# Graph attention and a top-2 mixture of experts: expert tiles made of two halves of 256 rows, and an fp16 cast moved from VectorE to ScalarE

## The chip, the core and the metric

One core of a Trainium2 chip runs the whole kernel. Its engines work side by side, each through its own program in order: PE (TensorE, matrix products), DVE (VectorE), ACT (ScalarE), POOL (GpSimd) and SP (SyncE, which here only issues DMA transfers). They wait for each other through semaphores. The metric is the device time of one execution in microseconds (us), the median of several runs.

## The reference

The input x is 128 x 128 tokens of 128 features; adj is a 128 x 128 graph. There are 8 experts with a hidden width of 512.

```python
# x + GNN(layernorm(x)), then x + FFN(layernorm(x))
Wh = einsum('bnf,fo->bno', h, W)
e = leaky_relu((Wh @ a1)[:, :, None] + (Wh @ a2)[:, None, :], 0.2)
e = where((adj > 0) | eye(N), e, -inf)
h_prime = elu(softmax(e) @ Wh)
...
probs = softmax(xt @ Wr + br); top_p, top_idx = top_k(probs, 2)
weights = top_p / top_p.sum(-1, keepdims=True)
xe = xn * ln_g + ln_b                       # for each expert
y = gelu(xe @ W1 + b1) @ W2 + b2            # for each expert
out = sum over the two chosen experts of weights * y
```

The 16,384 tokens give 32,768 pairs of a token and an expert.

## The kernel before

The program is written out by hand, engine by engine, with semaphores; nothing reorders it. It has three stages and a bridge.

**First stage** (`phase_a`): 32 groups of 4 x 128 tokens pass through a software pipeline of steps s. In one step each engine works on several groups at different depths: layer norm, graph attention, second norm and routing. Every second step (k odd, `routes`) also routes the 8 blocks of the last two groups: DVE picks the two experts (`picks`), PE counts the rank of each pair with small matmuls, DVE turns the ranks into row numbers (`places`). These are called routing steps below, the others plain steps. For a group g, ACT writes the normalized rows `xn` in step g+1 (L535); DVE casts them to fp16 (`hi`, L765) and writes the rest `lo` = xn - hi (L771) in step g+3, both into `row_out`, a ring of four groups. POOL then writes the rows to `rows_d` in DRAM with 8 indirect DMAs for each group (L461), each row to a place in the region of its expert. The ACT program of a step ends with the copy of `hT` (L543), in routing steps followed by a small exponential (L546); the next step begins with the softmax exponentials (L486), which wait for DVE's `nmx`.

**Bridge**: DVE turns the counts of rows into tables (L853 to L871): for each tile its first row and its expert. SP fills the rows behind each expert's end with empty ones (L372, L374), waits for all scatters, and loads the first tiles.

**Second stage** (`phase_b`): 71 tiles (`NT`) of 512 rows (`TP`), each of one expert. An expert's last tile may be filled with empty rows. For each tile: SP loads the routing data `meta_in` (L385) and the rows, transposed by the DMA, into `rT` (L387), four tiles ahead; PE makes the up product (L1067 to L1069: four chunks of the hidden width, each three matmuls over 512 rows), ACT the gelu and an fp16 copy (L564, L568, two halves), DVE the low fp16 part (L903); PE makes the down product (L1082: 48 matmuls over 128 columns); DVE adds the bias and applies the weight (L914, L917) and computes the indices (L891 to L896); POOL scatters the result with 4 indirect DMAs of 128 rows (L471) to `y_d`, rows that belong to no pair being dropped. Buffers are a ring of four (`RB`, `YB`): DVE's L891 of tile t waits until the scatters of tile t-4 have landed. In PE's program the up product of tile t+1 stands ahead of the down product of tile t. The weights are addressed through the expert's number in a register; PE's sequencer works out an address for each block of weights.

**Third stage**: SP reads `y_d` back, DVE adds it to x, and ACT issues the stores.

## Time and profile before

| | |
|---|---|
| median of 3 runs | 893.66 us (893.43 to 895.0) |
| the profiled execution | 889.18 us, its span 887.1 us |
| loading x, first steps | to about 77 us |
| first stage, two steps | about 22 us |
| last scatter of rows to first matmul of the experts | 414.4 to 422.2 us |
| second stage, first up product to last scatter | 422.2 to 816.5 us |
| third stage | 817.7 to 887.1 us |
| busy over the span: PE, DVE, ACT, POOL | 75%, 77%, 62%, 63% |

How to read it: busy shares are averages over stages that have different limits, so each stage is read by itself. PE's matmuls are pipelined: a record is longer than the distance to the next one, and the distance is what counts. For POOL every scatter shows some 1 us of work and, before it, 0.30 us in which it waits for nothing that the profile shows ("issue"). SP's rows are DMA issues.

### The profile page before, as it was taken

The numbers are of one execution on the slowest core, as the hardware profiler recorded it, in microseconds if no ns is written. First come the engines' busy times: TensorE is split into PE (matmuls) and PEld (weight loads), VectorE is DVE, ScalarE is ACT, GpSimd is POOL, SyncE is SP. The second block draws the span as 40 slices with busy tenths as digits, with TensorE's granted clock in tenths as the row PEclk, the third lists the DMA queues.
The fourth block names the chain that finished last, engine by engine and source line by source line (L and its number), as shares of the span: only waits on it lengthen the run. The fifth ranks groups of instructions, "written<-read, shape, count | busy, mean of one in ns | idle before, by whom it ended". The sixth has DMA issues, their size and how long they took to land.

```text
span 887.1 us, 20738 instructions
## 1 busy us (share of the span) xinstructions
PE 668.9 (75%) x5958; PEld 499.6 (56%) x5959; DVE 679.0 (77%) x2336; ACT 549.2 (62%) x1023; POOL 555.2 (63%) x564
## 2 busy tenths in 40 slices
PE   2777777777777776583999999999999999992000
PEld 2566666666666665420577777777777777771000
DVE  5798898989898989864577777777777777771890
ACT  3777676767676766422677777777777777770000
POOL 1007777777777777775277777777777777776000
PEclk9998888888888888555899999999999999996555
DMA  6744111111111111117354544444444454431999
GB/s 193 207 135 121 51 50 50 50 50 48 50 50 54 46 53 50 53 53 164 60 93 99 101 90 98 99 89 101 98 99 91 98 105 98 91 88 42 423 407 284
DMA packets 176418, 94.91 MB, mean 107 GB/s; under 512 B 123080, under 2 KB 164957, under 8 KB 174320
## 3 DMA queue, kind: packets, MB, share of 16 engines
q1 hardware_dynamic: 142448, 51.82, 24.7%
q0 software_dynamic: 17280, 34.13, 12.3%
q10 hardware_dynamic: 16640, 8.39, 3.2%
q8 instruction: 20, 0.33, 0.2%
q14 instruction: 30, 0.25, 0.1%
HBM read 30.76 MB, written 46.74 MB: 87 GB/s over the span
## 4 chain that ended last, share of the span: by engine, by line
issue 26%; POOL 23%; DVE 14%; DMA 11%; PE 11%; ACT 10%; SPq 2%; POOLq 1%; ACTq 0%; DVEq 0%
POOL y_d L471 20%; DMA x<-in_x_dram 7%; ACT arena L535 4%; ACT arena L524 4%; PE ps L1017 3%; POOL rows_d L461 3%; DMA w2l<-y_d 3%; PE ps L951 2%; PE ps L972 1%; DVE st L628 1%; PE ps L974 1%; DVE x L797 1%; DVE row_out L771 1%; DVE x L925 1%; DVE x L927 1%
## 5 line engine op out<-in xcount | busy, mean ns | idle before, releaser
L471 POOL DMA_INDIRECT y_d<-w_stage,y_idx x284 | 292.6, 1030 | 108.5 <-issue 108.2
L461 POOL DMA_INDIRECT rows_d<-row_out,idx x256 | 256.7, 1003 | 113.4 <-issue 91.5
L564 ACT ACTIVATE arena<-ps 128x1024 f32<-128x1024 f32 x142 | 145.0, 1021 | 93.0 <-PE ps L1069 93.0
L1082 PE MATMUL ps<-w2h,arena 128*128 x2272 | 200.2, 220 | 2.0 <-DVE arena L903 2.0
L1082 PE MATMUL ps<-w2l,arena 128*128 x1136 | 196.0, 220 | 0.0
L1082 PEld LDWEIGHTS ps<-w2h,arena 128*128 128x128 f16 x2272 | 177.4, 98 | 19.4 <-issue 2.9
L903 DVE TENSOR_TENSOR arena<-arena 128x1024 f16<-128x1024 f32 x142 | 168.2, 1221 | 12.3 <-ACT arena L568 12.2
L568 ACT CAST arena<-arena 128x1024 f16<-128x1024 f32 x142 | 148.5, 1046 | 8.3
L951 PE MATMUL ps<-ident,arena 128*128 128x128 f32 x384 | 76.0, 332 | 72.6 <-ACT arena L524 38.9
L1067 PE MATMUL ps<-w_stage,w1h 128*128 128x512 f16 x284 | 108.5, 382 | 16.0 <-DMA w_stage<-rows_d 14.6
L1082 PEld LDWEIGHTS ps<-w2l,arena 128*128 128x128 f16 x1136 | 111.5, 98 | 0.1
L1068 PE MATMUL ps<-w_stage,w1h 128*128 128x512 f16 x284 | 108.4, 382 | 0.0
L1069 PE MATMUL ps<-w_stage,w1l 128*128 128x512 f16 x284 | 108.4, 382 | 0.0
L951 PEld LDWEIGHTS ps<-ident,arena 128*128 128x128 f32 x384 | 51.8, 167 | 88.3 <-ACT arena L535 36.9
L486 ACT ACTIVATE arena<-arena,nmx 128x128 f32<-128x128 f32 x128 | 49.8, 391 | 61.3 <-DVE nmx L740 61.3
L891 DVE SCALAR_TENSOR_TENSOR y_idx<-meta_in,code 128x4 int32<-128x4 f32 x71 | 15.9, 224 | 84.7 <-DMA y_d<-w_stage,y_idx 74.1
L524 ACT ACTIVATE arena<-x,nbias,rinv 128x128 f32<-128x128 f32 x128 | 52.7, 485 | 12.6 <-DVE nbias L802 12.5
L535 ACT ACTIVATE arena<-x,nbias,rinv 128x128 f32<-128x128 f32 x128 | 52.4, 482 | 9.2 <-DVE nbias L802 9.2
L1067 PEld LDWEIGHTS ps<-w_stage,w1h 128*128 x284 | 28.0, 98 | 43.0 <-issue 18.2
L974 PEld LDWEIGHTS ps<-wa_rep,arena 128*128 128x128 f32 x256 | 41.0, 227 | 19.8 <-issue 19.8
L917 DVE TENSOR_TENSOR w_stage<-w_stage,w_sel 128x512 f32<-128x512 f32 x71 | 49.1, 692 | 2.5
L914 DVE SCALAR_TENSOR_TENSOR w_stage<-b_rep,ps 128x512 f32<-128x512 f32 x71 | 48.2, 679 | 3.4 <-PE ps L1082 3.4
(169 smaller groups left out, 1122.6 us busy)
## 6 DMA issues: line engine op xcount, KB each, us to landing
x<-in_x_dram SPq DMA_DIRECT2D x16, 512.0 KB, 3.8
out_dram<-x ACTq DMA_DIRECT2D x16, 512.0 KB, 6.1
y_d<-w_stage,y_idx POOLq DMA_INDIRECT x284
w_stage<-in_L_ffn_W_dram SPq DMA_DIRECT2D x16, 256.0 KB, 5.6
rows_d<-row_out,idx POOLq DMA_INDIRECT x256, 2.3
w1h<-y_d SPq DMA_DIRECT2D x4, 1024.0 KB, 7.7
w1l<-y_d SPq DMA_DIRECT2D x4, 1024.0 KB, 7.6
w2h<-y_d SPq DMA_DIRECT2D x4, 1024.0 KB, 8.0
```

The lines of the kernel that those rows point to most:

```text
L461: pool.indirect_dma_start(rows_d[:, :], bass.IndirectOffsetOnAxis(ap=idx[:, kg, n:n + 1], axis=0), row_out[:, kg, n % GB, :], None).then_i ...
L471: pool.indirect_dma_start(y_d[:, :], bass.IndirectOffsetOnAxis(ap=y_idx[:, k, c:c + 1], axis=0), yw[:, k % YB, c, :], None, bounds_check=P ...
L524: last = act.activation(h[:, q, b, :], x1_of(g, b), ACT.Identity, bias=nbias[:, q, b:b + 1], scale=rinv[:, q, b:b + 1])
L535: last = act.activation(xn[:, q, b, :], x1_of(g, b), ACT.Identity, bias=nbias[:, q, GB + b:GB + b + 1], scale=rinv[:, q, GB + b:GB + b + 1])
L564: act.activation(hid(q)[:, v, :], ps_up[:, v, :], ACT.Gelu, scale=1.0 / WS).then_inc(s_gelu, 1)
L568: act.copy(hid_h(q)[:, v, :], hid(q)[:, v, :]).then_inc(s_hid_hi, 1)
L903: dve.tensor_tensor(hid_l(q)[:, v, :], hid(q)[:, v, :], hid_h(q)[:, v, :], ALU.subtract).then_inc(s_hid_lo, 1)
L951: last = pe.transpose(dst[:, b, :], src[:, q, b, :], ident[:, :])
L1067: pe.matmul(ps_up[:, c, :], w1h[:, v], rT[:, kr, 0, :], start=True, stop=False)
L1068: pe.matmul(ps_up[:, c, :], w1h[:, v], rT[:, kr, 1, :], start=False, stop=False)
L1069: last = pe.matmul(ps_up[:, c, :], w1l[:, v], rT[:, kr, 0, :], start=False, stop=True)
L1082: last = pe.matmul(ps_y(q)[:, n, :], part(q)[:, c, n * 128:(n + 1) * 128], w[:, v], start=c == 0 and m == 0, stop=c == HC - 1 and m == 2)
```

## The change

A tile keeps its 512 rows but consists of two halves of 256 rows (`TH`), each with an expert and a first row of its own. `NH` = (32768 + 8 * 255) // 256 = 135 halves make `NT` = 68 tiles; before, (32768 + 8 * 511) // 512 = 71. The tables get an entry for each half (`TABW` 136, before 72). SP issues two loads of `meta_in` and two transposes for a tile, and fills 256 instead of 512 empty rows behind each expert. PE's up product has 24 matmuls over 256 rows instead of 12 over 512, and addresses for two experts; its down product takes its weights from one expert for the first two blocks of 128 rows and from the other for the last two. DVE compares the routing data with the two experts' codes in one instruction of its own, then adds and multiplies, and adds the bias in two instructions, one for each half.

Apart from this, the fp16 cast of `xn` leaves DVE's step g+3 and becomes the last instruction of ACT's step g+2, with the waits that DVE had for it.

```diff
-NT = (PAIRS + E * (TP - 1)) // TP
-TABW = (NT + 3) // 4 * 4
+TH = TP // 2
+NH = (PAIRS + E * (TH - 1)) // TH
+NT = (NH + 1) // 2
+TABW = (NH + 3) // 4 * 4
...
             def load_rows(t, k):
-                r = sp.value_load(tabs[0:1, bass.ds(t, 1)], min_val=0, max_val=E * CAP)
-                sp.dma_start(meta_in[:, k, :, :], rows_d[bass.ds(r, TP), D:ROW].rearrange("(c p) r -> p c r", p=128))\
-                    .then_inc(s_meta_in[k], 16)
-                sp.dma_start_transpose(rT[:, k, :, :], rows_h[bass.ds(r, TP), 0:2 * D]).then_inc(s_rT[k], 16)
+                if k % 2 == 0:
+                    sp.load(row_regs, tabs[0:1, bass.ds(t * 2, 4)])
+                rows = [sp.snap(row_regs[k % 2 * 2 + n], min_val=0, max_val=E * CAP) for n in range(2)]
+                for n, r in enumerate(rows):
+                    sp.dma_start(meta_in[:, k, n * TC // 2:(n + 1) * TC // 2, :],
+                                 rows_d[bass.ds(r, TH), D:ROW].rearrange("(c p) r -> p c r", p=128)).then_inc(s_meta_in[k], 16)
+                for n, r in enumerate(rows):
+                    sp.dma_start_transpose(rT[:, k, :, n * TH:(n + 1) * TH], rows_h[bass.ds(r, TH), 0:2 * D])\
+                        .then_inc(s_rT[k], 16)
...
+                g, q, kg = s - 2, k % 2, (k + 2) % 4
+                if group(g):
+                    act.wait_ge(s_xn, g + 1)
+                    if since(g, 4):
+                        act.wait_ge(s_scat[kg], (g - kg) * 32)
+                    hi = row_out[:, kg, :, 0:D // 2].bitcast(F16)
+                    act.copy(hi[:, :, 0:D - 1], xn[:, q, :, 0:D - 1]).then_inc(s_xn_hi, 1)
...
-                    dve.wait_ge(s_xn, g + 1)
-                    if since(g, 4):
-                        dve.wait_ge(s_scat[kg], (g - kg) * 32)
-                    dve.tensor_copy(hi[:, :, 0:D - 1], xn[:, q1, :, 0:D - 1]).then_inc(s_xn_hi, 1)
...
-                    c_t = code[:, bass.ds(t, 1)]
-                    dve.scalar_tensor_tensor(y_idx[:, kr, :], meta_f[:, :, 1], c_t, meta_f[:, :, 0],
-                                             ALU.is_equal, ALU.add)
-                    dve.scalar_tensor_tensor(w_sel[:, kr, :], meta_f[:, :, 1], c_t, meta_f[:, :, 2],
-                                             ALU.is_equal, ALU.mult).then_inc(s_sel, 1)
+                    c_t = spread(code[:, bass.ds(t * 2, 2)], HALVES, 2)
+                    dve.tensor_tensor(halves(first[:, :]), halves(meta_f[:, :, 1]), c_t, ALU.is_equal).then_inc(s_sel, 1)
+                    dve.wait_ge(s_sel, 3 * t + 1)
+                    dve.tensor_tensor(y_idx[:, kr, :], meta_f[:, :, 0], first[:, :], ALU.add)
+                    dve.tensor_tensor(w_sel[:, kr, :], meta_f[:, :, 2], first[:, :], ALU.mult).then_inc(s_sel, 1)
...
-                    dve.scalar_tensor_tensor(yw[:, r, :, :], spread(b2_rep[:, bass.ds(e * D, D)], [128, TC, D], 1), WS,
-                                             ps_y(q), ALU.mult, ALU.add).then_inc(s_y_sum, 1)
+                    for n in range(2):
+                        e = dve.snap(e_regs[k % 2 * 2 + n], min_val=0, max_val=E - 1)
+                        v = slice(n * TC // 2, (n + 1) * TC // 2)
+                        last = dve.scalar_tensor_tensor(yw[:, r, v, :], spread(b2_rep[:, bass.ds(e * D, D)], [128, TC // 2, D], 1),
+                                                        WS, ps_y(q)[:, v, :], ALU.mult, ALU.add)
+                    last.then_inc(s_y_sum, 1)
...
                     for c in range(HC):
-                        v = bass.ds(e * H + c * 128, 128)
-                        pe.matmul(ps_up[:, c, :], w1h[:, v], rT[:, kr, 0, :], start=True, stop=False)
...
+                        for n, e in enumerate(es):
+                            v, w = bass.ds(e * H + c * 128, 128), slice(n * TH, (n + 1) * TH)
+                            pe.matmul(ps_up[:, c, w], w1h[:, v], rT[:, kr, 0, w], start=True, stop=False)
...
                         for c in range(HC):
-                            v = bass.ds(e * H + c * D, D)
+                            v = bass.ds(es[n * 2 // TC] * H + c * D, D)
```

On DVE, in a step of the first stage, the cast stood between two steps of the iteration for the inverse root (`guess`, `root`, `ratio` on 12 values; `arena` holds `xn` here). Before:

```order
L752 TENSOR_TENSOR root<-guess 128x12
L628 BN_STATS st<-x 128x6 x4
L758 SCALAR_TENSOR_TENSOR root<-root,veps 128x12
L765 CAST row_out<-arena 128x4x127
L768 SCALAR_TENSOR_TENSOR root<-root,guess 128x12
L771 TENSOR_TENSOR row_out<-arena,row_out 128x4x127
L774 TENSOR_TENSOR guess<-root 128x12
```

Now the two steps of the iteration stand next to each other, and the low part follows:

```order
L769 TENSOR_TENSOR root<-guess 128x12
L645 BN_STATS st<-x 128x6 x4
L775 SCALAR_TENSOR_TENSOR root<-root,veps 128x12
L781 SCALAR_TENSOR_TENSOR root<-root,guess 128x12
L784 TENSOR_TENSOR row_out<-arena,row_out 128x4x127
L787 TENSOR_TENSOR guess<-root 128x12
```

On ACT, at the border between a plain step and the routing step after it, the copy of `hT` was followed by the softmax exponentials. Before:

```order
L524 ACTIVATE arena<-x,nbias,rinv 128x128 x4
L535 ACTIVATE arena<-x,nbias,rinv 128x128 x4
L543 COPY arena<-ps 128x512
L486 ACTIVATE arena,sm<-arena,nmx 128x128 x4
L492 ACTIVATE arena<-arena 128x512
L498 COPY arena<-ps 128x512
```

Now the cast stands between them, and in routing steps behind the small exponential:

```order
L534 ACTIVATE arena<-x,nbias,rinv 128x128 x4
L545 ACTIVATE arena<-x,nbias,rinv 128x128 x4
L553 COPY arena<-ps 128x512
L563 CAST row_out<-arena 128x4x127
L496 ACTIVATE arena,sm<-arena,nmx 128x128 x4
L502 ACTIVATE arena<-arena 128x512
L508 COPY arena<-ps 128x512
```

On SP, the loads of one tile of the second stage (`ISA` rows set registers). Before:

```order
L384 TENSOR_LOAD tabs
L384 ISA x2
L385 ISA
L385 DMA meta_in<-rows_d 128x4x4
L387 ISA
L387 DMA_TRANSPOSE w_stage<-rows_d 128x2x512
```

Now, for a tile of even number; an odd one lacks the first row:

```order
L390 TENSOR_LOAD tabs
L391 ISA
L393 DMA meta_in<-rows_d 128x2x4
L393 ISA
L393 DMA meta_in<-rows_d 128x2x4
L396 ISA
L396 DMA_TRANSPOSE w_stage<-rows_d 128x2x256
L396 ISA
L396 DMA_TRANSPOSE w_stage<-rows_d 128x2x256
```

The second transpose of a tile now stands behind a second load of `meta_in` and the first transpose.

## Rows read from the trace of the kernel before

**Rows 1.** Busy time by stretch (us), second stage; instructions in brackets.

```profile
core 0: us, PE busy (x) PEld busy (x) DVE busy (x) ACT busy (x) POOL busy (x), PEclk, DMA share, GB/s
639.00:692.00 53.00, 53.00 (x606) 38.72 (x604) 41.07 (x72) 40.53 (x41) 40.81 (x41) 1.00 0.47 97
```

**Rows 2.** Timeline of POOL, second stage: start us, duration, instruction [idle before].

```profile
452.19 1.02 POOL L471 DMA_INDIRECT y_d<-w_stage,y_idx  x1 [0.30 <-issue]
...
603.30 1.13 POOL L471 DMA_INDIRECT y_d<-w_stage,y_idx  x1 [0.30 <-issue]
...
811.62 0.98 POOL L471 DMA_INDIRECT y_d<-w_stage,y_idx  x1 [0.31 <-issue]
```

**Rows 3.** Timeline of DVE, second stage.

```profile
601.88 0.22 DVE L891 SCALAR_TENSOR_TENSOR y_idx<-meta_in,code 128x4 int32<-128x4 f32 x1 [1.15 <-DMA y_d<-w_stage,y_idx]
...
602.36 2.35 DVE L903 TENSOR_TENSOR arena<-arena 128x1024 f16<-128x1024 f32 x2
604.63 0.68 DVE L914 SCALAR_TENSOR_TENSOR w_stage<-b_rep,ps 128x512 f32<-128x512 f32 x1
...
805.49 0.69 DVE L917 TENSOR_TENSOR w_stage<-w_stage,w_sel 128x512 f32<-128x512 f32 x1
```

**Rows 4.** Timeline of PE, second stage: first matmul of an up, down and up product.

```profile
602.60 0.38 PE L1067 MATMUL ps<-w_stage,w1h 128*128 128x512 f16 x1
...
605.18 0.28 PE L1082 MATMUL ps<-w2h,arena 128*128 x2
...
607.87 0.38 PE L1067 MATMUL ps<-w_stage,w1h 128*128 128x512 f16 x1
```

**Rows 5.** Line L1082, PE's sequencer: duration ns min/median/max, first and last start us.

```profile
L1082 PEldq FUSED_REGOPS  x284: 46/46/46, 430.4 to 800.8; - x142
L1082 PEldq ALU_OP  x284: 32/32/32, 430.5 to 801.0; - x142
```

**Rows 6.** Timeline of SP: loads of the first tile and of one in the middle.

```profile
418.18 0.40 SPq L385 DMA_DIRECT2D meta_in<-rows_d  x1
418.71 1.34 SPq L387 DMA_TRANSPOSE w_stage<-rows_d  x1
...
602.18 1.25 SPq L387 DMA_TRANSPOSE w_stage<-rows_d  x1
```

**Rows 7.** PE's first matmul of the second stage, from its timeline.

```profile
422.19 0.61 PE L1067 MATMUL ps<-w_stage,w1h 128*128 128x512 f16 x1 [14.64 <-DMA w_stage<-rows_d]
```

**Rows 8.** Busy time by stretch, as Rows 1, half a microsecond.

```profile
605.50:606.00 0.50, 0.50 (x13) 0.50 (x11) 0.50 (x1) 0.50 (x1) 0.22 (x1) 1.00 0.00 0
```

**Rows 9.** Timeline of DVE, a plain step of the first stage.

```profile
268.40 0.15 DVE L758 SCALAR_TENSOR_TENSOR root<-root,veps 128x12 f32<-128x12 f32 x1
268.47 0.41 DVE L765 CAST row_out<-arena 128x508 f16<-128x508 f32 x1
...
268.92 0.69 DVE L771 TENSOR_TENSOR row_out<-arena,row_out 128x508 f16<-128x508 f32 x1
...
270.58 0.14 DVE L786 SCALAR_TENSOR_TENSOR guess<-ratio 128x12 f32<-128x12 f32 x1
270.75 0.17 DVE L788 SCALAR_TENSOR_TENSOR rinv<-guess,root 128x12 f32<-128x12 f32 x1
```

**Rows 10.** The chain that ended last, same step: start us, us, what.

```profile
268.55 0.34 DVE row_out L765
```

**Rows 11.** Waits of ACT, 120 to 300 us: total us, times, longest us.

```profile
ACT arena L486 <- DVE nmx L740: 33.2, 8, 4.2
ACT arena L510 <- PE ps L974: 12.8, 8, 2.2
```

**Rows 12.** Timeline of ACT, end of a plain step.

```profile
253.49 0.56 ACT L543 COPY arena<-ps 128x512 f32<-128x512 f32 x1
```

**Rows 13.** Timeline of POOL, first stage: first scatters of two pairs of groups.

```profile
66.86 1.18 POOL L461 DMA_INDIRECT rows_d<-row_out,idx  x1 [21.54 <-DVE row_out L708]
...
356.02 0.96 POOL L461 DMA_INDIRECT rows_d<-row_out,idx  x1 [1.19 <-issue]
```

54 lines of the change are left out of this document (30 added, 24 removed).

## The prediction

> **What bounds the kernel now.** I read the page, then the busy time by stretch, then the timelines of each stage.
>
> In the second stage two engines stand at their limit together: in 53 us, ten tiles, PE shows no idle time and POOL 41 scatters [rows 1], each preceded by 0.30 us of its own issue. POOL decides by a hair. The first scatter of tile 2 starts at 452.19 and the last tile's at 811.62 [rows 2]; 272 scatters lie between them, so one takes 1.3214 us and a tile 5.286. Most scatters last 0.98, about one in a tile 1.13 [rows 2]; that one runs beside DVE's L903. PE's tile follows from the starts of its products [rows 4]: 2.58 us for 12 up matmuls (0.215 each), 2.69 for 48 down matmuls (0.056), in sum 5.27. POOL has work in reserve: the last tile's result is ready at 806.18 (L917 starts at 805.49 and takes 0.69 [rows 3]), and its first scatter starts at 811.62 [rows 2], 5.4 us later. So POOL's queue sets the end of this stage as long as PE loses less than that reserve. DVE waits 1.15 us in each tile for POOL's scatters of four tiles ago [rows 3].
>
> In the first stage the pairs of steps follow each other as DVE permits in plain steps and as PE and ACT permit in routing steps. POOL gets a pair's first rows at 66.86 and the thirteenth pair after it at 356.02 [rows 13], 22.2 us a pair. It waits 1.19 us ahead of the latter [rows 13]; after it 47 scatters follow without a wait, the last at 414.4,, and the bridge begins when they have landed. So what the first stage saves up to 356 counts.
>
> **The change, part by part.**
>
> The cast leaves DVE. In the plain step the cast is on the chain that ended last, with 0.34 us [rows 10]. But it filled a gap: L758 and L768 depend on each other, and such a pair, L786 and L788, starts 0.17 us apart with nothing between [rows 9]. From L758 to the low part L771 it is 0.52 us now [rows 9]. Then it is 0.17 and one short start of 0.09, so 0.26 is saved, and the value comes out of DVE earlier by that. In routing steps ACT starts later for another reason: it waits for PE (L510 behind L974, 12.8 us in 8 pairs [rows 11]), so DVE's gain buys nothing there. 13 pairs give 13 x 0.26 = 3.4 us. Bounds: 0, if something else ends those steps, and 27 x 0.34 = 9.2, if all 27 steps gain the whole piece.
>
> ACT receives the cast. Nearest row: a copy of 512 columns from PSUM, 0.56 [rows 12], of which the overlap with the next leaves some 0.5. Behind a routing step ACT waits 4.2 us for `nmx` anyway [rows 11]. Behind a plain step the softmax exponentials queue behind the cast, and after them `ex` and the copies; the wait for PE, on average 1.6 us [rows 11], takes the 0.5 up. Without this cover it costs 13 x 0.5 = 6.5. The scatter that the cast waits for is that of four groups ago, a step earlier than DVE asked for it.
>
> The bridge. DVE's tables are almost twice as wide; that and the empty rows (half as many bytes now) lie beside POOL's 47 scatters. I take nothing for them. The first tile's rows arrive later: a second load of routing data stands ahead of the transposes, 0.53 from one issue to the next [rows 6], and a second transpose behind the first. One issue of 512 rows takes 1.34 [rows 6]; two of 256 take together between that and 2.68. I take the middle, +0.6: part of it goes with the rows, part with the instruction, and no row says how much of either. On DVE the bias falls into two instructions: 0.68 [rows 3] becomes at most 0.68 + 0.17 (the start of a short instruction, rows 9). The setting of registers adds some 0.2. PE waits for these rows with 14.64 us of idle time [rows 7], and the whole second stage shifts with them: 0.5 + 0.6 + 0.2 + 0.2 = +1.5, between 0.8 and 2.5.
>
> The second stage. Three tiles less are 12 scatters less on POOL, which remains back to back: 12 x 1.3214 = 15.9 us. PE first: a line through the two steps (0.056 for 128 columns, 0.215 for 512) gives 0.109 for 256; 24 of them 2.61 instead of 2.58, a tile 5.30. By the nearest row, two of 128 for one of 256, it is 24 x 0.112 = 2.69, a tile 5.38. POOL's reserve covers this: over 66 tiles PE may take about 0.07 more than POOL, 5.36, before the last result comes too late; at 5.38 it costs 1.3 us.
>
> The Trainium skill speaks against halves: "TensorE: Matmul & The Clock Gate", section "Back-to-back issue gap", gives sustained spacings of 81 ns for 128 columns and 131 ns for 512. By these (98 for 256 by interpolation, an estimate from that page) the up product would go from 1.57 to 2.35 us and a tile cost 0.78 more. The trace disagrees with both, with 56 and 215 ns [rows 4]; the same section's isolated gap agrees with them.
>
> DVE's additions (one more short instruction ahead of L903, the second bias) are about 0.4 us in a tile and lie in its wait of 1.15 [rows 3]. Where POOL's landing releases DVE, the low part and the down product come 0.2 later once, out of POOL's reserve. POOL's scatter itself may change, as its 1.13 instead of 0.98 shows that DVE's work can lengthen it: without any such hit a tile is 4 x 1.29 = 5.16, with a second one 5.43. Over 68 tiles that is -9 to +9. I keep what is measured, since L903 does not change.
>
> SP's loads of a tile start four tiles ahead. The transpose is issued at 602.18 [rows 6], no data moves from 605.50 on [rows 8], and PE takes the rows at 607.87 [rows 4]: 2.4 us of slack. The additions of 0.5 + 0.6 us fit.
>
> Sum: -3.4 + 1.5 - 15.9 = -17.8. Against the profiled execution, 889.2 - 17.8 = 871.4. That execution was 4.5 us under the median of the runs shown; the sum applies to both, so for the median 893.7 - 17.8 = **875.9 us**.
>
> **The rivals.**
>
> *ACT's cast is not covered.* Speaks against it: the waits counted are 1.6 us on average, three times the cast [rows 11]. Speaks for it: `ex` comes 0.5 later and DVE needs it soon after. Time: 875.9 + 6.5 = 882.4.
>
> *PE becomes the bound through its sequencer.* A down product needs addresses of weights for two experts, so each register row doubles: 4 more of 46 + 32 ns in a tile [rows 5], 0.31 us, ahead of which the sequencer has just been held by the wait for L903. If that is not hidden, PE's tile is 5.61 and 66 x (5.61 - 5.36) = 16.5 of the gain goes: 892.4. If the up product's registers (as many again) count too, 913. Against it: these rows exist now, and the down product still starts a matmul every 0.056 us.
>
> *A half costs more than its share.* If a matmul over 256 rows took 0.14 us instead of 0.109, PE's tile would be 5.30 + 24 x 0.031 = 6.05, and 66 x (6.05 - 5.36) = 45.5 more: 921. Against it: over 128 columns, with as many weight loads in half the time, the step is 0.056 [rows 4], in line with 0.215. That page of the Trainium skill, with its sustained spacings, stands for this rival.
>
> *The rows come too late: slower than before.* If the second transpose begins only when the first has landed, its rows arrive 0.5 + 3.3 us later than now, 1.4 beyond the slack. The loads are released by the result of four tiles before, so the ring of four tiles grows by 1.4, each tile by 0.36: 68 x 0.36 = 24.5, and the first tile another 2.7. Time: 875.9 + 27 = 903. It decides from a delay of 2.4 us on. Against it: transposes of different tiles already follow each other in the start of the stage without PE starving; for it: no row shows two in flight.
>
> *POOL's scatters get longer.* A second hit in each tile: 875.9 + 9 = 885. For it, on DVE a compare and a product over small tiles of SBUF are new. "SBUF — State Buffer" of the Trainium skill, section "SBUF: two separate sides", says that a DVE instruction with two SBUF inputs and a GpSimd one that reads SBUF lock each other out of a shared port; L903 is of that kind, and the 1.13 agrees.
>
> *The change does not do what it says*: fewer tiles is a constant of the program; no chance.
>
> **How the numbers follow.** Forecast 0.67 (869 to 882), uncovered cast 0.07 (882), longer scatters 0.06 (885), scatters without hits 0.04 (867), PE's sequencer 0.08 (892, in a third of it 913), late rows 0.07 (903), dear halves 0.01 (921). The range of 8 in 10 takes in the first four: 867 to 886. Faster by over 0.2% (below 891.9; about what a measurement of this kernel can tell from no change): 0.67 + 0.07 + 0.06 + 0.04 = 0.84. The sequencer's 892 lies at the edge: same 0.05. Slower by over 0.2%: 0.07 for late rows, 0.03 for the sequencer and 0.01 for dear halves, 0.11.
>
> **What would show it.** In the changed profile: 272 scatters at L471's successor with 0.30 of issue before them and 1.32 us apart; a PE tile of 5.27 to 5.36 without a wait for the transposes; a pair of steps shorter by 0.26, ACT's wait for L974's successor shorter by 0.5; the first up product some 2 us earlier than 422.2. A wait of PE for the transposes, a POOL that waits for results, or a pair of unchanged length would prove the step wrong that it belongs to.

## The result and the profile after

The changed kernel takes 890.03 us, median of 5 runs (888.90 to 890.82), against 895.0 (5 runs, 893.43 to 895.29) for the kernel before: a ratio of 0.9948, interval 0.9934 to 0.9963. It is faster by 5 us where 17.8 were forecast, and it lies 4 us above the range.

The profiled executions say something else at first sight: 890.82 after, 889.18 before. POOL's first row scatter tells why. It started at 66.86 before [rows 13] and at 71.83 after; in the profiles of the other kernels below it lies between 67.5 and 74.3. The profile of before had an early start, so I compare stage by stage (us, each from one start to the next; a row scatter writes `rows_d`, a y scatter `y_d`):

| stretch | before | after | difference |
|---|---|---|---|
| start to first row scatter | 66.9 | 71.8 | +5.0 |
| first to last row scatter | 347.6 | 349.2 | +1.6 |
| last row scatter to PE's first up matmul | 7.8 | 8.4 | +0.6 |
| first up matmul to first y scatter | 15.5 | 15.9 | +0.4 |
| first to last y scatter | 377.8 | 372.1 | -5.7 |
| last y scatter to the end | 71.6 | 71.6 | 0 |

Twelve scatters fewer brought 5.7 us where 15.9 were expected: one takes 372.1 / 271 = 1.373 us now, 1.335 by the same count before. POOL's timeline of after, second stage (columns as in rows 2), has the first scatter, one tile with the first of the next, and the last:

```profile
445.30 1.74 POOL L481 DMA_INDIRECT y_d<-w_stage,y_idx  x1 [23.33 <-issue]
...
613.66 0.98 POOL L481 DMA_INDIRECT y_d<-w_stage,y_idx  x1 [0.30 <-issue]
614.95 0.98 POOL L481 DMA_INDIRECT y_d<-w_stage,y_idx  x1 [0.30 <-issue]
616.23 1.28 POOL L481 DMA_INDIRECT y_d<-w_stage,y_idx  x1 [0.30 <-issue]
617.82 0.98 POOL L481 DMA_INDIRECT y_d<-w_stage,y_idx  x1 [0.30 <-issue]
...
817.42 0.98 POOL L481 DMA_INDIRECT y_d<-w_stage,y_idx  x1 [0.30 <-issue]
```

POOL still works back to back, with 0.30 us ahead of each scatter. But the long scatter of a tile, 1.13 in [rows 2], takes 1.28 here. Over the middle tiles (the 11th to the 58th) it is 1.256 on average (1.108 before), and a tile takes 5.425 instead of 5.28. DVE's timeline at the same place:

```profile
614.87 0.16 DVE L909 TENSOR_TENSOR first<-meta_in,code 128x4 f32<-128x4 f32 x1 [1.13 <-DMA y_d<-w_stage,y_idx]
615.06 0.16 DVE L911 TENSOR_TENSOR y_idx<-meta_in,first 128x4 int32<-128x4 f32 x1
615.14 0.15 DVE L912 TENSOR_TENSOR w_sel<-meta_in,first 128x4 f32<-128x4 f32 x1
615.33 0.17 DVE L914 TENSOR_TENSOR w_sel<-w_sel,meta_in 128x4 f32<-128x4 f32 x1
615.43 2.36 DVE L921 TENSOR_TENSOR arena<-arena 128x1024 f16<-128x1024 f32 x2
```

A landing releases L909. From there to the low part (L921, two instructions of 1.22) it takes 0.56, called the way below, against 0.48 from 601.88 to 602.36 before [rows 3]: the compare has become a step of its own. (By the medians of the middle tiles the way grew from 0.48 to 0.57, and it starts 0.11 instead of 0.14 ahead of a scatter.) The first low part ends at 616.65, 0.42 into the scatter that began at 616.23. Before, it ended at 603.58, 0.28 into the one of 603.30.

PE does what the prediction said. Its timeline of after, early in the stage, first matmul of an up product, of a down product and of the next up product:

```profile
446.48 0.27 PE L1091 MATMUL ps<-w_stage,w1h 128*128 128x256 f16 x1
...
449.10 0.28 PE L1106 MATMUL ps<-w2h,arena 128*128 x2
...
451.78 0.27 PE L1091 MATMUL ps<-w_stage,w1h 128*128 128x256 f16 x1
```

2.62 and 2.68, a tile 5.30, while POOL still has little in reserve. Later PE follows POOL's 5.425; its busy time by stretch shows 53.00 of 53.00 in both cases (as in rows 1), so that full busy column is no proof of a bound.

In the first stage twelve pairs of steps (about 74 to 340 us after, 69 to 336 before) take 22.204 us each on average, before 22.223. DVE did become lighter; the busy time by stretch, 116 to 338 us (columns as in rows 1), of before and of after:

```profile
116.00:338.00 222.00, 165.76 (x1042) 137.06 (x1042) 197.35 (x1056) 155.44 (x451) 162.27 (x161) 0.85 0.15 50
```

```profile
116.00:338.00 222.00, 165.66 (x1040) 135.38 (x1040) 192.95 (x1045) 165.59 (x470) 164.34 (x160) 0.85 0.15 50
```

DVE has 4.4 us less to do (197.35 to 192.95). Its waits in the same stretch (total us, times, longest), before:

```profile
DVE lg L713 <- PE ps L988: 14.0, 10, 2.0
DVE eq L692 <- PE ps L1033: 4.1, 8, 0.5
```

and after:

```profile
DVE lg L730 <- PE ps L1010: 10.0, 7, 2.3
DVE eq L709 <- PE ps L1055: 6.2, 10, 1.0
DVE x L790 <- ACT arena L502: 6.0, 10, 0.6
```

18.1 us of waiting became 22.2. All that DVE gained it now waits, for TensorE's logits and ranks and, new, for `ex` of ACT, which stands behind the cast there.

### The profile page after: what moved, and what is told of

Same layout as the page of the kernel before. It is cut to its first block, busy times and chain, and to the rows that moved or that the text cites. A ratio compares the mean times of both kernels' runs of the same rounds, so it can differ in the third digit from the quotient of the medians.

```text
span 889.1 us, 23337 instructions
## 1 busy us (share of the span) xinstructions
PE 669.3 (75%) x6594; PEld 572.5 (64%) x6595; DVE 668.7 (75%) x2419; ACT 553.0 (62%) x1043; POOL 556.0 (63%) x552
## 3 DMA queue, kind: packets, MB, share of 16 engines
q1 hardware_dynamic: 138656, 49.81, 23.2%
## 4 chain that ended last, share of the span: by engine, by line
issue 26%; POOL 24%; DVE 15%; ACT 14%; PE 12%; DMA 4%; POOLq 1%; SPq 0%; ACTq 0%; DVEq 0%
POOL y_d L481 21%; ACT arena L534 5%; ACT arena L545 5%; PE ps L1039 4%; POOL rows_d L471 3%; PE ps L973 3%; PE ps L994 2%; DMA w2h<-y_d 2%; DVE x L810 1%; DVE st L645 1%; ACT arena L496 1%; PE ps L996 1%; DVE x L947 1%; DVE arena L751 1%; DVE x L949 1%
## 5 line engine op out<-in xcount | busy, mean ns | idle before, releaser
L581 ACT ACTIVATE arena<-ps 128x1024 f32<-128x1024 f32 x136 | 138.8, 1021 | 102.9 <-PE ps L1093 100.6
L1106 PEld LDWEIGHTS ps<-w2h,arena 128*128 128x128 f16 x2176 | 165.1, 98 | 11.7 <-issue 4.4
L921 DVE TENSOR_TENSOR arena<-arena 128x1024 f16<-128x1024 f32 x136 | 161.1, 1222 | 13.0 <-ACT arena L585 12.9
L1091 PE MATMUL ps<-w_stage,w1h 128*128 128x256 f16 x544 | 149.5, 275 | 18.9 <-DMA w_stage<-rows_d 17.6
L1092 PE MATMUL ps<-w_stage,w1h 128*128 128x256 f16 x544 | 149.4, 275 | 0.0
L1093 PE MATMUL ps<-w_stage,w1l 128*128 128x256 f16 x544 | 149.3, 274 | 0.0
L585 ACT CAST arena<-arena 128x1024 f16<-128x1024 f32 x136 | 142.2, 1046 | 7.9
L1106 PEld LDWEIGHTS ps<-w2l,arena 128*128 128x128 f16 x1088 | 106.6, 98 | 0.5
L909 DVE TENSOR_TENSOR first<-meta_in,code 128x4 f32<-128x4 f32 x68 | 11.1, 163 | 80.8 <-DMA y_d<-w_stage,y_idx 69.8
L1091 PEld LDWEIGHTS ps<-w_stage,w1h 128*128 x544 | 53.6, 99 | 25.9 <-issue 20.1
L1093 PEld LDWEIGHTS ps<-w_stage,w1l 128*128 x544 | 53.6, 99 | 6.6
L1092 PEld LDWEIGHTS ps<-w_stage,w1h 128*128 x544 | 53.6, 99 | 5.7
```

Source lines behind the costliest of these rows:

```text
L581: act.activation(hid(q)[:, v, :], ps_up[:, v, :], ACT.Gelu, scale=1.0 / WS).then_inc(s_gelu, 1)
L585: act.copy(hid_h(q)[:, v, :], hid(q)[:, v, :]).then_inc(s_hid_hi, 1)
L921: dve.tensor_tensor(hid_l(q)[:, v, :], hid(q)[:, v, :], hid_h(q)[:, v, :], ALU.subtract).then_inc(s_hid_lo, 1)
L1091: pe.matmul(ps_up[:, c, w], w1h[:, v], rT[:, kr, 0, w], start=True, stop=False)
L1092: pe.matmul(ps_up[:, c, w], w1h[:, v], rT[:, kr, 1, w], start=False, stop=False)
L1093: last = pe.matmul(ps_up[:, c, w], w1l[:, v], rT[:, kr, 0, w], start=False, stop=True)
```

## The experiments

My theory after the result has two parts. **The held scatter:** a low part of DVE that is running shortly after a scatter's start holds that scatter; the longer way from the landing to the low part moves the low part's end further into the scatter. The rival: the scatter is long by its rows or by two experts in a tile. **The cast:** DVE's chain is not alone in setting the pairs; the rival is that it is, and that ACT's cast ate the gain.

### The two parts of the change apart

e1_cast_on_dve is the changed kernel with the cast put back:

```diff
-                    act.copy(hi[:, :, 0:D - 1], xn[:, q, :, 0:D - 1]).then_inc(s_xn_hi, 1)
+                    dve.tensor_copy(hi[:, :, 0:D - 1], xn[:, q1, :, 0:D - 1]).then_inc(s_xn_hi, 1)
```

> The changed kernel with the fp16 cast back on DVE (tiles of two halves alone). Theory A (the pairs of steps of the first stage keep their mean length of 22.2 us whatever DVE saves, since PE's granted clock shifts with it): first stage as before, about 890 us, within 1.5 of the changed kernel. Theory B (the cast's move saves its 3.4 us, and the loss lies elsewhere): 893.4. Theory C (ACT's cast costs time, because DVE now waits for ex behind it in each routing step): faster than the changed kernel, 886 to 888.

885.89 us, ratio to before 0.9904 (0.9884 to 0.9923); tile 5.416, pairs 22.187. e2_cast_only is the kernel before with ACT's cast alone (the reverse edit):

> The kernel before with the cast moved to ACT and nothing else (71 tiles of one expert each). Theory A: within 1.5 us of the kernel before (895.0), the mean pair of steps 22.2 us as before. Theory B: 891.6, the mean pair 21.95. Theory C: slower than before, 897 to 899, the mean pair above 22.3.

894.72 us, ratio 1.0011 (0.9995 to 1.0027); pairs 22.197, tile 5.279. So the tiles of halves alone bring 7.4 us by the medians, the cast's move brings nothing (between a gain of 0.4 and a loss of 2.4 by e2), and beside the halves it costs some 4 (0.9948 against 0.9904, intervals that do not touch). The longer scatter belongs to the halves.

The twelve pairs don't show all of the cast's cost. From the 193rd to the 241st of the 256 row scatters it takes 63.1 to 63.3 us in the five kernels with one cast on ACT and the first stage otherwise as it was (after, e2, e3, e8, e17), and 61.9 to 62.0 in the six with it on DVE (before, e1, e4, e5, e9, e10); from the first to the 193rd it takes 266.1 to 266.8 in all of them. So the move costs 1.2 us near the end of the first stage. Why just there, and what makes up the rest of the 4, is not shown.

### The way from the landing to the low part

e3_sel_early (the changed kernel; compare and weights ahead of the wait for the landing, only the index sum behind it):

```diff
+                    dve.tensor_tensor(w_sel[:, kr, :], meta_f[:, :, 2], first_t, ALU.mult).then_inc(s_sel, 1)
...
                     if since(t, RB):
                         dve.wait_ge(s_y_out[kr % YB], (t - kr) * (16 * TC // YB) + (kr // YB + 1 - RB // YB) * 16 * TC)
...
+                    dve.tensor_tensor(y_idx[:, kr, :], meta_f[:, :, 0], first_t, ALU.add).then_inc(s_sel, 1)
```

> The changed kernel with the compare and the two steps for the weights ahead of DVE's wait for POOL's scatters, so that only the indices lie between that landing and the low part L921. Theory D (one scatter of each tile is held until the first of the two low parts has ended; a longer path from the landing to the low part holds it longer): the path shrinks from 0.57 to about 0.25 us, the third scatter of a tile falls from 1.28 to 0.98, POOL's tile from 5.44 to 5.16, PE's 5.30 decides: 66 x 0.14 = 9 us less, about 881. Theory E (the scatters are longer because of the halves' own transfers, two transposes and two loads of routing data for a tile): scatters stay at 1.28, time at 890.

932.57 us, ratio 1.0432 (1.0411 to 1.0453): a miss by 50 us. POOL's and DVE's timelines of e3:

```profile
637.30 0.98 POOL L481 DMA_INDIRECT y_d<-w_stage,y_idx  x1 [0.31 <-issue]
638.59 1.81 POOL L481 DMA_INDIRECT y_d<-w_stage,y_idx  x1 [0.30 <-issue]
640.70 0.98 POOL L481 DMA_INDIRECT y_d<-w_stage,y_idx  x1 [0.30 <-issue]
```

```profile
638.19 0.16 DVE L916 TENSOR_TENSOR y_idx<-meta_in,first 128x4 int32<-128x4 f32 x1 [1.59 <-DMA y_d<-w_stage,y_idx]
638.31 2.36 DVE L923 TENSOR_TENSOR arena<-arena 128x1024 f16<-128x1024 f32 x2
```

The way is 0.12 now, and the low part starts ahead of a scatter, at 638.31 against 638.59. That scatter, the one before the one held until now, is held for almost the whole low part: it ends at 640.40, 0.87 behind the low part's end at 639.53. A tile takes 6.16.

e4_before_longer lengthens the way in the kernel before, by one short step that is waited for:

```diff
+                    dve.wait_ge(s_sel, 3 * t + 2)
+                    dve.tensor_tensor(spare[:, kr, :], w_sel[:, kr, :], meta_f[:, :, 3], ALU.add).then_inc(s_sel, 1)
```

> The kernel before with one more short DVE step (4 columns, waited for, into a spare tile) between the weights and the low part L903. Theory D: the path from the landing to the low part grows from 0.48 to about 0.7 us, the held scatter from 1.13 to 1.3 or more, POOL's tile from 5.29 to 5.45: 68 x 0.17 = 11 us more, about 906. Theory E (only the halves' transfers make scatters longer): scatters stay at 1.13, within 1.5 us of 895.

909.53 us, ratio 1.0172 (1.0152 to 1.0193). Its POOL and DVE:

```profile
614.39 1.38 POOL L472 DMA_INDIRECT y_d<-w_stage,y_idx  x1 [0.31 <-issue]
```

```profile
612.98 0.23 DVE L892 SCALAR_TENSOR_TENSOR y_idx<-meta_in,code 128x4 int32<-128x4 f32 x1 [1.15 <-DMA y_d<-w_stage,y_idx]
...
613.68 2.36 DVE L906 TENSOR_TENSOR arena<-arena 128x1024 f16<-128x1024 f32 x2
```

A way of 0.70, the low part's end 0.51 into the scatter, the scatter 1.38, the tile 5.515: 71 x 0.235 = 17 us for one step of 0.17 on four columns; the medians give 16 (893.33 to 909.53).

e5_low_first is e1 with the low parts ahead of the index and weight steps, so that no landing stands before them:

```diff
+                    for half in range(2):
...
+                        dve.tensor_tensor(hid_l(q)[:, v, :], hid(q)[:, v, :], hid_h(q)[:, v, :],
+                                          ALU.subtract).then_inc(s_hid_lo, 1)
                 if tile(t):
                     meta_f = meta_in[:, kr, :, :].bitcast(F32)
...
-                    for half in range(2):
```

> The changed kernel with the cast put back on DVE (as in e1_cast_on_dve), and in the second stage DVE's two low parts put ahead of the four index and weight steps of the same tile, so that the low parts no longer stand behind the wait for the scatter's landing. Theory of the held scatter: what prolongs one of a tile's four scatters is where the first low part starts against them, and in the changed kernel that place is fixed by the landing (start at -0.80, end at +0.42 of the third scatter). Released by ACT's cast instead, the low parts follow PE's step; POOL is no longer tied to them, its four scatters fit into 5.0 to 5.2 us, and the tile goes to PE's 5.30: against 5.416 in e1_cast_on_dve 68 x 0.12 = 8 us less, 878 us. If a low part then falls on the start of a scatter as in e3_sel_early, a tile is 5.6 to 6.2 and the time 900 to 935. Rival, the longer scatter belongs to its own rows (two experts in a tile) and not to DVE: tile 5.4 and 886 us, one scatter of each tile still at 1.25.

920.6 us, ratio 1.0301 (1.0262 to 1.0339), the bad case of the expectation. POOL and DVE of e5:

```profile
632.84 1.58 POOL L481 DMA_INDIRECT y_d<-w_stage,y_idx  x1 [0.30 <-issue]
```

```profile
632.34 2.35 DVE L900 TENSOR_TENSOR arena<-arena 128x1024 f16<-128x1024 f32 x2
```

Held without any landing ahead of the low part: its end at 633.56, 0.72 into the scatter, and the scatter goes on for 0.86 from there. A tile takes 5.87.

e8_low_one_input takes the second operand away, in the changed kernel; the low part of the activations is then missing from the result:

```diff
-                        dve.tensor_tensor(hid_l(q)[:, v, :], hid(q)[:, v, :], hid_h(q)[:, v, :],
-                                          ALU.subtract).then_inc(s_hid_lo, 1)
+                        dve.tensor_scalar(hid_l(q)[:, v, :], hid(q)[:, v, :], 0.0, None,
+                                          ALU.mult).then_inc(s_hid_lo, 1)
```

> The changed kernel with each of DVE's two low parts of a tile made from one operand in SBUF in place of two (the fp32 activations times zero, so the low part of the activations is left out of the result). Theory that the subtract of two SBUF operands holds the scatter: no scatter of a tile is over 1.05, POOL's four fit into 5.2 and the tile goes to PE's 5.30, 68 x 0.12 = 8 us less than the changed kernel. Theory that any DVE step of that place and length holds it: a scatter of each tile still goes on until that step's end + 0.85. Theory that the scatter is long by its rows: still 1.25, tile 5.42.

879.25 us in its one run, tile 5.329, close to what the first theory says, but the scatters decide for the second. POOL and DVE of e8:

```profile
609.78 1.13 POOL L481 DMA_INDIRECT y_d<-w_stage,y_idx  x1 [0.31 <-issue]
611.22 0.98 POOL L481 DMA_INDIRECT y_d<-w_stage,y_idx  x1 [0.30 <-issue]
```

```profile
609.37 0.69 DVE L921 TENSOR_SCALAR arena<-arena 128x1024 f16<-128x1024 f32 x1 [0.48 <-ACT arena L585]
611.37 0.69 DVE L921 TENSOR_SCALAR arena<-arena 128x1024 f16<-128x1024 f32 x1 [1.31 <-ACT arena L585]
```

The step of one operand holds too: end at 610.06, 0.28 into the scatter, which takes 1.13. The next one starts 0.15 after its scatter and holds nothing. The gain came from its 0.69 instead of 1.22.

Now the size can be read off. Each row is one scatter and the DVE step that runs at its start, from the lines above:

| kernel | step ends after the scatter's start | scatter | scatter from that end |
|---|---|---|---|
| before | 0.28 | 1.13 | 0.85 |
| e8 | 0.28 | 1.13 | 0.85 |
| after | 0.42 | 1.28 | 0.86 |
| e4 | 0.51 | 1.38 | 0.87 |
| e5 | 0.72 | 1.58 | 0.86 |
| e3 | 0.94 | 1.81 | 0.87 |

A scatter needs 0.85 from the step's end, and 0.98 without a step: so, by subtraction, it asks for something 0.98 - 0.85 = 0.13 after its start. The traces of all 18 kernels bear this out: behind the first tile of each, 1470 scatters to `y_d` took more than 1.00 us, and 1468 of them ended 0.85 to 0.87 behind the end of a low part (1138) or of the weight product, L917 of before and its successors (330). Which steps hold: the low part and the weight product, with two operands in SBUF, and e8's one-operand step from SBUF. The steps on four columns do not: in the trace of after 47 scatters had one running 0.13 after their start, and took 0.98 or 0.99. Nor does the bias, though it is as long as the weight product: L914 of the kernel before reads PSUM and ran from 604.63 to 605.31 [rows 3], and the scatter that began meanwhile took 0.98, as POOL's timeline of before shows:

```profile
604.74 0.98 POOL L471 DMA_INDIRECT y_d<-w_stage,y_idx  x1 [0.30 <-issue]
```

The Trainium skill, "SBUF — State Buffer", section "SBUF: two separate sides", names two kinds of DVE instruction that lock GpSimd out of ports that the two share: one in a two-port fast mode, during which GpSimd cannot write the descriptors of its DMAs, and one with two SBUF inputs, "only against a GpSimd op that reads SBUF". The held scatters agree for two SBUF inputs, and the scatter has its indices and rows in SBUF. e8's step, 0.69 us for the columns that take the subtract 1.22, may be of the first kind; no row names its mode. The page also says that whichever comes first has the ports for its whole instruction. The traces agree for DVE and show the scatter holding DVE only at its start: some 50 low parts that began between 0.04 ahead of a scatter and 0.03 into it left it at 0.98, and all ended 1.25 to 1.26 after its start, the earliest taking 1.30 instead of 1.22 (four others at 0.04 ahead held it). A low part that starts 0.24 into a scatter, as one does in the next experiment, takes 1.23 as ever.

So a long step holds a scatter if it starts more than 0.04 ahead of it and ends more than 0.13 into it. By this rule the low part should not start ahead of a scatter and should end at most 0.13 into the next. The way of before (0.48) is a little too long for that, that of e3 far too short. Two ways between, both on e1. e9_compare_ahead puts the compare alone ahead of the landing:

```diff
-                    if since(t, RB):
-                        dve.wait_ge(s_y_out[kr % YB], (t - kr) * (16 * TC // YB) + (kr // YB + 1 - RB // YB) * 16 * TC)
...
                     dve.tensor_tensor(halves(first[:, :]), halves(meta_f[:, :, 1]), c_t, ALU.is_equal).then_inc(s_sel, 1)
+                    if since(t, RB):
+                        dve.wait_ge(s_y_out[kr % YB], (t - kr) * (16 * TC // YB) + (kr // YB + 1 - RB // YB) * 16 * TC)
```

> The changed kernel with the cast on DVE (as in e1_cast_on_dve), and in the second stage only the compare of a tile's codes ahead of the wait for the scatter's landing; the index sum, the product and the weight sum stay behind it. The way from the landing to the low part gets shorter by the compare and its hand-over, some 0.16 + 0.09. Theory of the held scatter: a low part that runs at the moment some 0.13 after a scatter's start holds it until the low part's end, and the scatter takes 0.85 from there. In e1_cast_on_dve the first low part ends 0.26 to 0.42 into the third scatter; 0.25 sooner it ends at 0.05 to 0.17, the third scatter takes 1.0 and a tile 5.17 by POOL, so PE's 5.30 decides: 68 x 0.115 = 8 us less than e1_cast_on_dve, 878 us. If it comes so early that the low part already runs at 0.13 into the second scatter, that one is held to 1.9 as in e3_sel_early and the time is 900 to 930. Rival, the landing's own length or the two experts' rows make the third scatter long: 1.24, tile 5.42, 886 us.

882.98 us, ratio 0.9888 (0.9863 to 0.9914). POOL and DVE of e9, three tiles:

```profile
608.88 0.98 POOL L481 DMA_INDIRECT y_d<-w_stage,y_idx  x1 [0.30 <-issue]
610.17 0.98 POOL L481 DMA_INDIRECT y_d<-w_stage,y_idx  x1 [0.30 <-issue]
611.46 1.03 POOL L481 DMA_INDIRECT y_d<-w_stage,y_idx  x1 [0.30 <-issue]
...
614.19 2.01 POOL L481 DMA_INDIRECT y_d<-w_stage,y_idx  x1 [0.30 <-issue]
...
751.36 1.08 POOL L481 DMA_INDIRECT y_d<-w_stage,y_idx  x1 [0.30 <-issue]
752.75 0.98 POOL L481 DMA_INDIRECT y_d<-w_stage,y_idx  x1 [0.30 <-issue]
```

```profile
609.00 1.21 DVE L918 TENSOR_TENSOR arena<-arena 128x1024 f16<-128x1024 f32 x1
610.41 1.23 DVE L918 TENSOR_TENSOR arena<-arena 128x1024 f16<-128x1024 f32 x1 [0.19 <-ACT arena L578]
...
614.11 1.23 DVE L918 TENSOR_TENSOR arena<-arena 128x1024 f16<-128x1024 f32 x1
...
750.89 0.69 DVE L936 TENSOR_TENSOR w_stage<-w_stage,w_sel 128x512 f32<-128x512 f32 x1
...
752.71 1.29 DVE L918 TENSOR_TENSOR arena<-arena 128x1024 f16<-128x1024 f32 x1
```

In the first tile the low part starts 0.12 into a scatter and ends 0.04 into the next: no hold. The second low part waits for ACT and ends 0.18 into the fourth: 1.03, as the rule says. The tile of 614.19 shows the other edge: the low part starts 0.08 ahead of a scatter, which takes 2.01. At 752.71 it starts 0.04 ahead, and there the scatter keeps its 0.98 while the low part takes 1.29; the expectation had put this edge at 0.13 into the scatter. At 750.89 the weight product holds the scatter of 751.36, which takes 1.08. On average a tile takes 5.316, so PE's 5.30 nearly decides. In the profiles the second stage, first to last y scatter, is 6.6 us shorter than e1's (364.8 against 371.5); by medians it is 3 us in the whole, and the intervals of the two ratios overlap. e1's profile was the slowest of its runs.

e10_add_behind moves the weight sum behind the low parts instead:

```diff
-                    dve.wait_ge(s_sel, 3 * t + 2)
-                    dve.tensor_tensor(w_sel[:, kr, :], w_sel[:, kr, :], meta_f[:, :, 3], ALU.add).then_inc(s_sel, 1)
...
+                if tile(t):
+                    dve.wait_ge(s_sel, 3 * t + 2)
+                    dve.tensor_tensor(w_sel[:, kr, :], w_sel[:, kr, :], meta_f[:, :, 3], ALU.add).then_inc(s_sel, 1)
```

> As e1_cast_on_dve, with the weight sum of a tile put behind DVE's two low parts, so that compare, index sum and product alone stand between the landing and the low part: shorter by some 0.1 to 0.18. Theory of the held scatter: the first low part ends 0.12 to 0.3 into the third scatter, which takes 0.98 to 1.15; a tile goes to 5.27 to 5.30 and the time to 878 to 880. Rival as in e9_compare_ahead: no change, 886 us; and too early by the same rule: over 900.

884.83 us, ratio 0.9891 (0.9862 to 0.9919), tile 5.346; less than expected, yet on its side. e17_act_compare_ahead is e9's edit in the changed kernel itself:

> The changed kernel with the cast where the change put it, on ACT, and only the compare ahead of the landing, as in e9_compare_ahead. Theory of the held scatter: the second stage as in e9_compare_ahead, tile 5.31 to 5.33, so 68 x 0.1 = 7 us less than the changed kernel, 883 us; as far as the cast's place costs nothing, the same as e9_compare_ahead, otherwise up to 4 us more.

884.82 us, ratio 0.9899 (0.9872 to 0.9927), tile 5.342: 5 us below the changed kernel, and with the cast on ACT only 0.0011 above e9, inside both intervals. Its second stage is 6.4 us shorter than the changed kernel's (365.7 against 372.1), and the intervals of their two ratios do not touch: the compare's place accounts for most of what the changed kernel lost there. e9 has the lowest median of the versions that compute everything; e1, e10 and e17 are not told apart from it by medians.

### The cast and the pairs of steps

e6_cast_twice gives DVE of the kernel before the cast a second time, e11_no_cast takes it out of that kernel, e12_act_cast_twice gives ACT of the changed kernel a second one. In this order:

```diff
+                    dve.tensor_copy(twice[:, q1, :, 0:D - 1], xn[:, q1, :, 0:D - 1])
```

```diff
-                    dve.tensor_copy(hi[:, :, 0:D - 1], xn[:, q1, :, 0:D - 1]).then_inc(s_xn_hi, 1)
...
+            pool.memset(hi[:, :, :, 0:D - 1], 0.0).then_inc(s_row_set, 1)
```

```diff
+                    act.copy(twice[:, :, 0:D - 1], xn[:, q, :, 0:D - 1])
```

> The kernel before, with DVE's fp16 cast made a second time in every step of the first stage, into a tile that nobody reads. Theory that DVE's chain sets the routing pairs, as the prediction had it: a second cast costs what the prediction gave the removal, 0.26 in each of 13 pairs and up to the cast's own time of some 0.5 a step, so 3.4 to 13 us more, pairs of 22.5 to 23.2. Theory that the pairs keep 22.2 us because TensorE's granted clock gives back what a step gains or takes what it saves (0.84 in the kernel before, 0.92 and 0.78 in the changed one, with the same mean): pairs 22.2 and the time within 1.5 us of the kernel before.

> The kernel before without the fp16 cast on any engine: the high part of a row stays at zeros that are set once ahead of the loops, and the low part is the row less that, so the rows lose precision; all else runs as it did. With e6_cast_twice a second cast cost 0.52 in each pair of steps. Theory that DVE's chain alone sets the pairs: the removal gives as much back, 13 x 0.26 to 13 x 0.7, 3.4 to 9 us, pairs at 21.7. Theory that another limit lies just below (the steps follow TensorE's granted clock, whose low stretches move to take the room): pairs stay at 22.2 although no engine has the cast, the time is within 1.5 us of the kernel before, and the pairs differ among themselves, as they do with the cast on ACT (21.4 to 23.2).

> The changed kernel with ACT's fp16 cast made a second time in every step of the first stage, into a tile that nobody reads. If ACT's cast is covered, as the prediction had it, a second one is covered too or costs little: pairs of 22.2 to 22.3 and the last row scatter at 421 to 423. If ACT's casts stand on the path, a second costs its 0.5 in a step or in a pair: pairs of 22.7 to 23.2, the first stage 7 to 14 us longer.

e6: 902.74 us, ratio 1.0105 (1.0077 to 1.0134), pairs 22.75. e12: 897.25 in one run, pairs 22.73, first to last row scatter 355.1 instead of 349.2. e11, in which the rows keep no high part: 896.07 us, ratio 1.0034 (1.0014 to 1.0055), pairs 22.26; its profile's first row scatter came latest of all, at 74.3, and why the whole is 3 us longer is not shown. So a second cast in each step costs 0.5 a pair on either engine (it adds 0.55 us to DVE's busy time in a pair, 1.0 to ACT's), and one cast less gives nothing: the theory that DVE's chain alone sets the pairs falls with e11. e12 says that whatever covered ACT's cast is used up with the second at the latest.

I had taken TensorE's clock for the cause, because of this: e10 has the same instructions in the first stage as e1, but other pairs. Busy time by stretch, one pair a row, e1:

```profile
202.62:224.25 21.63, 16.55 (x104) 13.97 (x104) 19.73 (x106) 15.60 (x45) 15.51 (x16) 0.84 0.15 48
224.25:246.99 22.74, 16.61 (x104) 13.44 (x104) 19.71 (x106) 15.50 (x45) 15.88 (x16) 0.85 0.15 49
```

and e10:

```profile
224.97:246.13 21.16, 15.20 (x104) 13.07 (x104) 19.71 (x107) 15.59 (x45) 13.69 (x14) 0.92 0.14 46
246.13:269.33 23.20, 18.18 (x104) 14.78 (x104) 19.74 (x106) 15.64 (x45) 17.71 (x19) 0.78 0.15 50
```

21.16 at a granted clock of 0.92 and 23.20 at 0.78 sum to 44.36, e1's pairs to 44.37. To test it, e13_after_less_pe and e14_before_less_pe leave out a matmul of TensorE, of the changed kernel and of the one before; the attention weights then lack one of their two terms, and rows go to other experts:

```diff
-                    pe.matmul(ps_s, wa2_rep[:, :], hT[:, q, :, :], start=False, stop=False)
```

> The changed kernel without the matmul of the second attention vector (128x512, fp32, recorded as two of 0.77 us in each step), so the attention weights lack one of their two terms; the routing stays a routing, of other rows. Theory that TensorE at its granted clock stands beside DVE on the path of the first stage: with 3 us less of TensorE's work in each pair of 22.2, some of them on the path, pairs of 20.5 to 21.8, the granted clock higher than 0.846; the time 5 to 20 us below the changed kernel. Theory that DVE or ACT alone sets the steps: pairs 22.2, no change in the first stage.

> The same matmul left out of the kernel before, where the cast is on DVE. If TensorE is what eats the gain of the cast's move, with less of its work the move pays: pairs here longer than in e13_after_less_pe by 0.26 or more (the prediction's price), up to the 0.52 that the second cast cost. If the pairs of the two are alike, DVE's cast has no price of its own even so.

e13: 886.41 us, ratio 0.9925 (0.9895 to 0.9955), pairs 22.12. e14: 886.08, ratio 0.9924 (0.9893 to 0.9954), pairs 21.90. TensorE in e13, as the stretches above:

```profile
116.00:338.00 222.00, 174.35 (x1002) 151.47 (x1000) 192.28 (x1037) 165.11 (x472) 163.92 (x161) 0.69 0.15 50
```

With fewer matmuls (1002 against 1040) TensorE is busy for longer, 174.35 against 165.66, as the granted clock fell from 0.85 to 0.69. That is a larger share of the lower of its two levels (1.2 and 2.4 GHz). The pairs got shorter by 0.08 in e13 and by 0.33 in e14, where two matmul records of 0.76 us (mean in the trace of after) in each step were left out. That the clock kept them from getting shorter fits this and is not shown by it. With the cast on DVE (e14) the pairs are shorter by 0.2 than on ACT (e13), so the move does not pay here either.

e15_fill (on e9) and e16_act_fill (on e17) add matmuls where TensorE waits, `fill(8)` ahead of the wait for the scores and `fill(4)` ahead of that for h, in each second step:

```diff
+            def fill(n):
+                for _ in range(n):
+                    pe.matmul(ps[:, 7, 256:512], ident_b[:, :], mask_b[:, :].unsqueeze(1).to_broadcast([128, 2, 128]),
+                              start=True, stop=True)
```

> e9_compare_ahead (cast on DVE) with twelve matmuls of 128x256 bf16 in each second step of the first stage, eight where TensorE waits 2.1 us for the scores of the step before and four where it waits for ACT's h; they write a part of a PSUM bank that nobody reads. Theory that the steps follow TensorE's granted clock, and that this fell where TensorE had less to do: the granted clock of the pairs rises above 0.846, towards the 0.92 of the short pairs, and the pairs go to 21.2 to 21.9, the first stage 4 to 12 us shorter: 871 to 879 us. Theory that the clock only accompanies the steps and DVE or ACT sets them: pairs 22.2 or, where the added matmuls stand in front of needed ones, up to 23.5 (12 x 0.11 = 1.3 more), 883 to 900 us.

> The same matmuls with the cast on ACT (the changed kernel, the compare ahead of the landing, the twelve matmuls). If the clock was what ate the gain of the cast's move, the move pays here: pairs shorter than e15_fill by 0.26 or more. If not, pairs as in e15_fill.

e15: 893.53 us, ratio 0.9993 (0.9966 to 1.002), pairs 22.78 at 0.89. e16: 890.53, ratio 0.9962 (0.9939 to 0.9985), pairs 22.74 at 0.875. The clock rose as expected and the pairs grew by 0.6 and 0.5: a higher mean clock alone does not shorten them. But the added matmuls stand ahead of needed ones, so the two runs do not tell what the clock would do without them; DVE's wait for the logits in e15, 13.8 in e9:

```profile
DVE lg L723 <- PE ps L1014: 17.7, 9, 2.8
```

What remains: more work on DVE, ACT or TensorE costs 0.5 to 0.6 a pair, 0.4 less on DVE ends as waiting, and less on TensorE comes with a lower clock and gains 0.1 to 0.3. Why the pairs stay near 22.2 is not settled.

The traces hold one more thing that bears on it. Two pairs together take 44.35 to 44.40 all through e1 and e9, and 44.3 to 44.5 in e13 after its first two, although it has less to compute; in e6, e15 and e16 the pattern repeats over three pairs, 68.1 to 68.5. TensorE's granted clock changes in the same rhythm: in e1 it falls to the lower level, among other times, at 116.5, 160.9, 205.3, 249.6 and 294.0. And three different additions (0.55 us of DVE's busy time in a pair in e6, 1.0 of ACT's in e12, 0.65 of TensorE's in e15) all end at 22.73 to 22.78. So the 0.5 may be a step from one rhythm to another and no price in proportion to the work. What ties steps and clock together no run here shows.

## Why the prediction missed

**The second stage (-15.9; measured -5.7).** This is the step that failed: "I keep what is measured, since L903 does not change". L903 did not change, but the four small steps ahead of it did, and its place against POOL's scatter decides. 68 tiles x (5.425 - 5.28) = 9.9 us, the missing 10.2 within 0.3. The prediction had put those steps into DVE's wait of 1.15, where they cost DVE nothing; but the wait ends by a landing, and all that stands behind it moves the low part into the next scatter. The rival "POOL's scatters get longer" (885) named the port and priced a second hit at 9 us, a tile of 5.43. That 5.425 was measured is luck: the new small steps hit nothing, and it was the one hit there had been that grew. The bound "-9 to +9" stood in the text, but only 0.06 of the chance stood on its upper end.

**The cast (-3.4; measured 0 in the pairs, +1.2 at the end of the stage).** The step "From L758 to the low part L771 ... 0.26 is saved" is right for DVE: after, L775 and the low part L784 start at 272.98 and 273.25, 0.27 apart instead of 0.52, and DVE is less busy by 4.4 us in ten pairs. That it shortens the pair is the second step that failed, although L765 stood on the chain that ended last [rows 10]: the freed time became waits. The lower bound 0 was named, and taken for the less likely.

**ACT's cover.** "The wait for PE, on average 1.6 us, takes the 0.5 up" counted too much cover: in e12 another 0.5 in each step costs 0.5 a pair, and `ex` comes late enough that DVE waits 0.6 for it once in each pair. By e2 the move cost 1.4 us by medians (interval from a gain of 0.4 to a loss of 2.4), beside the halves some 4, with e9's edit 1.

**The bridge (+1.5; measured +1.0).** 0.6 to the first up matmul and 0.4 from there to the first scatter. The nearness is in part luck. From SP's first load of routing data to PE's first matmul it takes 1.4 more (5.41 against 4.01), above the 1.1 that the two loads were given, but that load comes 0.8 sooner behind the last row scatter (2.98 against 3.76), for which the prediction had taken nothing. A transpose of 256 rows takes 1.22 us of SP (mean of 136), one of 512 took 1.25 [rows 6]: the time goes with the instruction, near the upper end of the bound.

**PE's tile (5.30).** As predicted, by the line through 0.056 and 0.215. The register rows and the later rows, rivals with 892 and 903, did not come about: PE waits once for rows, at the start of the stage.

**The range.** Longer scatters had a rival of their own at 0.06, and a cast that gains nothing was the lower bound of its term (the rival at 0.07 kept the gain and added a cost on ACT); the range ended at 886 because no case had both. Together, 875.9 + 10.2 + 3.4 = 889.5. That this comes so near to 890.03 is in part luck: the median of before was 895.0 beside the changed kernel and 893.7 in the prediction, and the stages of the two profiles, without the start, differ by 3.1 us where the medians differ by 5.0.

## What to carry to other kernels

Where POOL issues indirect DMAs back to back, look at which long DVE step is running when a scatter starts: here a step that reads two operands from SBUF, or one at 0.69 us for 1024 columns, held it until the step's end if that end came later than 0.13 us into it, and a short step put ahead cost as much as it moved that end. Shortening the way is no safe direction (0.56 to 0.12 cost 0.7 us a tile in e3); let the long step start with or behind a scatter and end in the first 0.13 us of the next. A step on the chain that ended last is a candidate, not a price: doubling it and leaving it out take two runs and show whether it costs, saves, or only does one of the two.

## What the runs showed of the hardware that was not expected

A held scatter of 0.98 us ends 0.85 to 0.87 behind the step that holds it, 1468 times out of 1470. Who starts first decides, with the edge at 0.04 us ahead of the scatter; a low part that begins 0.24 into it disturbs neither. One step of 0.17 us on four columns cost 16 us in the whole (e4).

With a matmul taken from each step TensorE's granted clock was 0.69 instead of 0.85, and TensorE was busier by 8.7 us in 222; with matmuls added it was 0.89. Two kernels with the same first stage had pairs of 21.6 and 22.7, or of 21.2 and 23.2, with the same sum.
